# The bias of keys and values as one more product, with ScalarE copying the sums out

**Trace summary.** One profiled execution on the slowest core, in us unless ns is written; L12 is line 12 of the kernel. 1 busy time (PEld: TensorE's weight loads), 2 busy tenths in 40 slices (PEclk: granted clock), 3 DMA queues, 4 the chain that ended last, 5 costly groups with the idle time before them and its releaser, 6 DMA issues. The chain is left out here.

```text
span 581.1 us, 9284 instructions; the slowest of 8 cores (576.0 to 581.1 us)
## 1 busy us (share of the span) xinstructions
PE 510.8 (88%) x3504; PEld 287.8 (50%) x3504; DVE 429.5 (74%) x631; ACT 301.4 (52%) x460; POOL 361.8 (62%) x253
## 2 busy tenths in 40 slices
PE   2699899698989999799999899998785899999875
PEld 1587676333423544224444245443444677866653
DVE  5776396588989777858778986756169899988545
ACT  2263221575776768477766668588563323332211
POOL 2240359679899999998489671977140145666620
PEclk9999899999999999989999999999997999999878
DMA  7916913620700714200906700000030920100000
GB/s 191 294 56 230 232 45 127 144 39 1 182 2 2 200 37 104 78 0 15 223 1 150 251 1 2 1 1 1 28 81 22 257 85 19 37 2 1 0 1 36
DMA packets 30162, 46.18 MB, mean 79 GB/s; under 512 B 5443, under 2 KB 17347, under 8 KB 30118
## 3 DMA queue, kind: packets, MB, share of 16 engines
q1 hardware_dynamic: 28822, 43.36, 27.5%
q10 hardware_dynamic: 1296, 2.23, 1.1%
HBM read 33.51 MB, written 12.06 MB: 78 GB/s over the span
## 5 line engine op out<-in xcount | busy, mean ns | idle before, releaser
L688 DVE TENSOR_REDUCE nm<-score 128x2 f32<-128x1024 f32 (+3 forms) x140 | 151.7, 1112 | 37.1 <-PE score L670 21.1
L1310 ACT ACTIVATE plain<-score 128x1024 f32<-128x1024 f32 (+1 forms) x112 | 97.5, 901 | 34.9 <-PE score L1100 18.6
L1364 POOL TENSOR_TENSOR base<-base,plain 128x2048 f32<-128x2048 f32 x22 | 99.6, 4527 | 13.5 <-PE acc L1120 9.1
L1100 PE MATMUL score<-q,k 98*128 98x512 bf16 (+7 forms) x384 | 88.1, 330 | 5.8 <-DVE nm L688 2.3
L1162 DVE TENSOR_TENSOR base<-base,plain 128x1536 f32<-128x1536 f32 (+1 forms) x30 | 62.4, 2080 | 9.5 <-PE acc L1120 4.2
L1310 ACT ACTIVATE base<-score 128x1024 f32<-128x1024 f32 x48 | 48.7, 1027 | 19.8 <-PE score L1106 14.1
L670 PE MATMUL score<-k,q 48*128 48x512 bf16 (+3 forms) x336 | 49.4, 334 | 6.0 <-DVE nm L688 2.7
L1120 PE MATMUL acc<-plain,vg 128*32 128x512 f32 (+3 forms) x576 | 50.8, 464 | 1.2 <-ACT plain L1310 1.1
L1100 PEld LDWEIGHTS score<-q,k 112*128 112x128 bf16 (+1 forms) x384 | 28.3, 98 | 43.3 <-DVE nm L688 17.2
L670 PEld LDWEIGHTS score<-k,q 48*128 48x128 bf16 x336 | 13.6, 93 | 48.9 <-issue 21.2
L1466 POOL TENSOR_TENSOR m_rstd<-m_rstd,m_half 128x1 f32<-128x1 f32 x10 | 6.4, 636 | 49.0 <-DVE m_rstd L1462 49.0
(11 more groups left out here) (302 smaller groups left out, 1183.9 us busy)
## 6 DMA issues: line engine op xcount, KB each, us to landing
q<-piece_scratch SPq DMA_DIRECT2D x32, 192.0 KB, 4.7
k<-piece_scratch SPq DMA_DIRECT2D x32, 192.0 KB, 5.9
piece_scratch<-n_pieces SPq DMA_DIRECT2D x12, 256.0 KB, 3.8
piece_scratch<-raws SPq DMA_DIRECT2D x6, 512.0 KB, 4.3
raws<-in_W_in SPq DMA_DIRECT2D x4, 768.0 KB, 11.0
q<-in_query SPq DMA_DIRECT2D x8, 256.0 KB, 5.0
v_scratch<-ys ACTq DMA_DIRECT2D x8, 256.0 KB, 3.9
vg<-v_scratch SPq DMA_DIRECT2D x4, 512.0 KB, 6.6
```

The costliest lines, as they stand in the source:

```text
L688: return vec.tensor_reduce(out, src, AX.X, ALU.max, negate=True)
L1100: mm = nc.tensor.matmul(banks[x][:, y], kst[n % SLOTS][c, place_, j * P:(j + 1) * P], qst[n % SLOTS][c, place_, h * HALF + t0:(h + 1) * HA ...
L1310: nc.scalar.activation(tile_of(n, v)[:, heads[0]:heads[-1] + 1, t0:HALF].rearrange("p (b a) t -> p b a t", a=each), score[k % RING][:, :, ...
L1364: nc.gpsimd.tensor_tensor(total, total, tile_of(n, v)[:, :, t0:HALF], ALU.add)\
```

**Starting point.**

- time, median of 3 runs: 584.21 us
- profiled execution: span of its slowest core: 581.1 us
- PE busy: 510.8 us (88%)
- DVE busy: 429.5 us (74%)
- ACT busy: 301.4 us (52%)
- POOL busy: 361.8 us (62%)
- mean granted TensorE clock, cores 0 to 7: 0.970 to 0.982

**Reference program.**

```
x = x + attn_a(layernorm(x))
x = x + ffn(layernorm(x))
# attn_b(layernorm(x)); here X is that normalised input
h = layernorm(X) * ln_w + ln_b
qkv = h @ W_in + b_in              # 512 -> 3 * 512
Q, K, V = split(qkv, 3)
Q, K = rope_half(Q), rope_half(K)
A = sum over tokens of (K / norm(K)) * V
Y = (A[:, None, :] * Q) @ W_out + b_out
x = x + Y + X
x = x + ffn(layernorm(x))
```

**Patch.** The bias row of keys and values goes into a tile `bkv`, rounded: its partitions 0 to 63 hold the high half and 64 to 127 the low half of the same row. `unit64` is a 128x128 matrix whose every entry is 2/128, so that one product `unit64` by `bkv` puts high plus low into each row of the bank. Each projection of keys or values now starts with that product, as a 13th matmul. ScalarE copies the bank to SBUF where VectorE added the bias. The queries keep their addition. The halves are made in step 2 (`bhigh` on ScalarE, `blow` at the end of VectorE's list). The bias is read back by two DMAs in place of one. An unused semaphore of the first attention is dropped.

```diff
@@ -1569,7 +1568,7 @@
 
 PREP = {'pe': "turn low00 low10 low01 low11 square0 bias0 bias1 bias2 bias3 square1", 'dve': "lw0 wol0 lw9 lw7 wol1 lw1 lnbb lw11 fix0 lw2 wol2 wol3 lw5 fix1 newton0 newton1 rest newton2 newton3 addb", 'act': "onb onat woh0 woh1 hw9 hw3 hw7 hw2 woh2 hw0 hw1 woh3 filt0 filt1 root0 hw10 root1 round table", 'pool': "hw5 hw11 hw8 hw4 start hw6"}
 LOW_AT = {0: (6, 8, 3), 1: (4, 10), 2: ()}
-ORDER = {'pe': ("k out h2 turnx down0 outt gat down oproj up v", "out turnx oh h2 gat outt down0 down up k oq oproj v", "turnx oh oprod h2 turnl downl gat down up k oproj v cols oq"), 'dve': ("rest addx lw sum top stats norm tri norm2 gate keep", "addx htl ohtl top rest kv sum stats kadd gate norm norm2 qadd vadd keep", "aql htl addx top gatel sum stats ohtl kadd norm gate norm2 kv keep qadd vadd acol lowout"), 'act': ("round n1t gat uph exps grown", "n1t hth gat ohth round exps sq grown", "n1t hth ohth n1tl expsl gat wout exps sq qt grown aqh"), 'pool': ("rstd rr", "rstd summed rr krot keep", "rstd keep rr krot summed qrot")}
+ORDER = {'pe': ("k out h2 turnx down0 outt gat down oproj up v", "out turnx oh h2 gat outt down0 down up k oq oproj v", "turnx oh oprod h2 turnl downl gat down up k oproj v cols oq"), 'dve': ("rest addx lw sum top stats norm tri norm2 gate keep blow", "addx htl ohtl top rest kv sum stats gate norm norm2 qadd keep", "aql htl addx top gatel sum stats ohtl norm gate norm2 kv keep qadd acol lowout"), 'act': ("round n1t gat uph exps bhigh grown", "n1t hth gat ohth round exps kcopy sq grown vcopy", "n1t hth ohth n1tl expsl gat wout exps kcopy sq qt grown vcopy aqh"), 'pool': ("rstd rr", "rstd summed rr krot keep", "rstd keep rr krot summed qrot")}
 
 
 def step_order(engine, s):
@@ -1596,7 +1595,7 @@
         ident, bout = w["ident"], w["bout"]
         ex = Experts(nc, ctx, "m_", w)
         lnw, lnb = w["lnw"], w["lnb"]
-        bin_ = sb("bin", [P, 3 * E])
+        bq, bkv = sb("bq", [P, E]), sb("bkv", [P, 2, E], F32R)
         win, wo, wout, grown = w["win"], w["wo"], w["wout"], w["grown"]
         woh, wol = sb("woh", [P, KC, E], F32R), sb("wol", [P, KC, E], F32R)
         winh, winl = sb("winh", [P, KC, 3 * E], F32R), sb("winl", [P, KC, 3 * E], F32R)
@@ -1619,6 +1618,7 @@
         ss, rinv = sb("ss", [P, 2, 1]), sb("rinv", [P, 2, 1])
         summed = late.summed
         ones = sb("ones", [P, 1])
+        share, unit64 = sb("share", [P, 1]), sb("unit64", [P, P], F32R)
         acol = sb("acol", [P, KC])
 
         t0, t1, hl, bw, bu, b0, b1, tq = (bank(n) for n in ("t0", "t1", "hl", "bw", "bu", "b0", "b1", "tq"))
@@ -1636,6 +1636,7 @@
         s_rk, s_rq, s_grown = sem("rk"), sem("rq"), sem("grown")
         s_fold2, s_col, s_acol, s_whp = (sem(n) for n in ("fold2", "col", "acol", "whp"))
         s_brow, s_bin, s_woh, s_wol, s_lnbb = (sem(n) for n in ("brow", "bin", "woh", "wol", "lnbb"))
+        s_split = sem("split")
         s_ownh, s_ownr, s_ot, s_ohTh, s_ohTl = (sem(n) for n in ("ownh", "ownr", "ot", "ohTh", "ohTl"))
         s_wouth, s_woutl, s_aqh, s_aql = (sem(n) for n in ("wouth", "woutl", "aqh", "aql"))
         NCONST, NCONSTB, NROPED = 4, 5, 4
@@ -1697,7 +1698,10 @@
             for n in range(3):
                 sp.dma_start(bias_scr[n], b_rows[32 * n:32 * n + 1]).then_inc(s_brow, 16)
             sp.wait_ge(s_brow, 16 * 3)
-            sp.dma_start(bin_[:], bias_scr.rearrange("n o e -> o (n e)").broadcast_to([P, 3 * E])).then_inc(s_bin, 16)
+            rows = bias_scr.rearrange("n o e -> o (n e)")
+            sp.dma_start(bq[:], rows[:, 0:E].broadcast_to([P, E])).then_inc(s_bin, 16)
+            sp.dma_start(bkv[:].rearrange("p w e -> p (w e)").bitcast(F32), rows[:, E:3 * E].broadcast_to([P, 2 * E]))\
+                .then_inc(s_bin, 16)
             sp.wait_ge(s_wl, 3 * KC)
             for n in range(NROPED):
                 part = slice(n * TB // NROPED, (n + 1) * TB // NROPED)
@@ -1722,15 +1726,16 @@
         def _(pe):
             mmul = nc.tensor.matmul
 
-            def product(b, xh, xl, wh, wl, col):
+            def product(b, xh, xl, wh, wl, col, fresh=True):
                 for c in range(KC):
                     for n, (x, y) in enumerate(((xh, wh), (xl, wh), (xh, wl))):
-                        mm = mmul(b[:], x[:, c * P:(c + 1) * P], y[:, c, col:col + E], start=(c == 0 and n == 0),
+                        mm = mmul(b[:], x[:, c * P:(c + 1) * P], y[:, c, col:col + E], start=(fresh and c == 0 and n == 0),
                                   stop=(c == KC - 1 and n == 2))
                 return mm
 
             def project(t, b, part, done):
-                product(b, hTh[:, t % 2], hTl[:, t % 2], winh, winl, part * E).then_inc(done, 1)
+                mmul(b[:], unit64[:], bkv[:, part - 1], start=True, stop=False)
+                product(b, hTh[:, t % 2], hTl[:, t % 2], winh, winl, part * E, fresh=False).then_inc(done, 1)
 
             def columns():
 
@@ -1881,6 +1886,7 @@
                         if 0 <= t < NT:
                             if t == 0:
                                 pe.wait_ge(s_wl, 3 * KC)
+                                pe.wait_ge(s_split, 4)
                             pe.wait_ge(s_hTl, t + 1)
                             if t >= 1:
                                 pe.wait_ge(s_kb, t)
@@ -2075,14 +2081,11 @@
                     elif name == "stats":
                         if 0 <= second < NT:
                             second_stats(second)
-                    elif name == "kadd":
-                        if 0 <= t < NT:
-                            dve.wait_ge(s_k, t + 1)
-                            if t == 0:
-                                dve.wait_ge(s_bin, 16)
-                            if t >= 2:
-                                dve.wait_ge(s_kv, t - 1)
-                            vec.tensor_tensor(k[:, t % 2], b0[:], bin_[:, E:2 * E], ALU.add).then_inc(s_kb, 1)
+                    elif name == "blow":
+                        if s == 2:
+                            dve.wait_ge(s_split, 2)
+                            low = bkv[P // 2:P]
+                            vec.tensor_tensor(low, low.bitcast(F32), q[P // 2:P].bitcast(F32), ALU.subtract).then_inc(s_split, 1)
                     elif name == "tri":
                         if s == 1:
                             dve.wait_ge(s_const, 16 * NCONST)
@@ -2114,14 +2117,7 @@
                         if s in OWN_PROJECT_AT:
                             i = OWN_PROJECT_AT.index(s)
                             dve.wait_ge(s_q, i + 1)
-                            vec.tensor_tensor(q[:, i], tq[:], bin_[:, 0:E], ALU.add).then_inc(s_qb, 1)
-                    elif name == "vadd":
-                        if 0 <= t < NT:
-                            i = t % 2
-                            dve.wait_ge(s_v, t + 1)
-                            if t >= 2:
-                                dve.wait_ge(s_summed, t - 1)
-                            vec.tensor_tensor(v[:, i], b1[:], bin_[:, 2 * E:3 * E], ALU.add).then_inc(s_vb, 1)
+                            vec.tensor_tensor(q[:, i], tq[:], bq[:], ALU.add).then_inc(s_qb, 1)
                     elif name == "lowout":
                         for c in OUT_AT.get(s, ()):
                             low_out(c)
@@ -2209,6 +2205,26 @@
                         if s == 0:
                             act.wait_ge(s_const, 16 * NCONST)
                             nc.scalar.activation(w["up"][:], w["up"][:], ACT.Copy, scale=0.5).then_inc(s_uph, 1)
+                    elif name == "bhigh":
+                        if s == 2:
+                            act.wait_ge(s_bin, 16 * 2)
+                            act.wait_ge(ex.s_half, 3)
+                            nc.scalar.activation(unit64[:], ident[:], ACT.Identity, scale=0.0, bias=share[:]).then_inc(s_split, 1)
+                            act.wait_ge(s_fa, 4)
+                            nc.scalar.copy(q[P // 2:P].bitcast(F32R), bkv[P // 2:P].bitcast(F32)).then_inc(s_split, 1)
+                            nc.scalar.copy(bkv[0:P // 2], bkv[0:P // 2].bitcast(F32)).then_inc(s_split, 1)
+                    elif name == "kcopy":
+                        if 0 <= t < NT:
+                            act.wait_ge(s_k, t + 1)
+                            if t >= 2:
+                                act.wait_ge(s_kv, t - 1)
+                            nc.scalar.copy(k[:, t % 2], b0[:]).then_inc(s_kb, 1)
+                    elif name == "vcopy":
+                        if 0 <= t < NT:
+                            act.wait_ge(s_v, t + 1)
+                            if t >= 2:
+                                act.wait_ge(s_summed, t - 1)
+                            nc.scalar.copy(v[:, t % 2], b1[:]).then_inc(s_vb, 1)
                     elif name == "sq":
                         if 0 <= t < NT:
                             act.wait_ge(s_kb, t + 1)
@@ -2276,6 +2292,7 @@
                 else:
                     ex.pool_start(pool)
```

(6 more changed lines are left out.)

**Forecast.** The prediction took TensorE to bound the last part, from 466 us on. Products 3.7 us plus setup 1.2 us less relief 2.2 us gave +2.7 us, 586.9 us, range 584.3 to 589.0.

**Outcome.** The edit cost 0.63% of the run time.

The changed kernel takes 1.0063 times the time before (95% interval 1.0048 to 1.0077): 587.87 us against 583.39 us in the medians of 7 runs each, and by the ratio 3.7 us more (2.8 to 4.5). It is slower by 0.6%. Run once more in a later session, unaltered, it came to 1.0061 times (1.0047 to 1.0074).

What follows compares the result with a forecast made beforehand.

Steps and rivals of the forecast that it cites:

- TensorE sets the pace: Last part, from 466 us: TensorE busy 11.37 of 11.50 us per period to 512.17 us; nothing there waits for VectorE.
- sixteen products cost 3.7 us: Last part, two added TensorE matmuls per token tile, 0.233 us each: 3.7 us, all on the path.
- the setup's subtraction: Step 2, one VectorE subtraction of 1,024 elements a partition before the addition at 463.32 us: 1.2 us on the path.
- its ScalarE copies: Step 2, three ScalarE copies, made once, said to fall in ScalarE's idle time around 459 us.
- VectorE's relief: Sixteen VectorE additions of 0.69 us removed: nothing back up to 512 us, 2.2 us back from 512.2 to 543 us.
- half of 4.4 us of idle time: TensorE's idle stretches of 0.86, 1.42 and 2.13 us, 512.2 to 543 us: 2.2 us expected back; last stretch stays.
- way to the other side: Relief removes all 4.4 us idle, 1.2 us setup hides, about 1 us won at last value tile: 582.5 us; faster 0.12.
- ScalarE takes the copies without holding anyone: Last part: ScalarE, under 40% busy, takes the key and value copies, 0.59 us each, without delaying any engine.
- The sum, +2.7 us: Whole kernel: products 3.7 plus setup 1.2 minus relief 2.2 us, slower by 2.7 us; chance of slower 0.71.
- The time, 586.9 us: Whole changed kernel: predicted time 586.9 us, range 584.3 to 589.0.

**Why the prediction was right, and where its terms were off.**

The main cause of the slowdown is TensorE's sixteen added products, one matmul of 512 columns at the head of each projection of keys or values, in a stage that TensorE bounds. With such a product alone added to the kernel before, the stretch of the projections grew from 91.3 to 94.5 us; with the product alone taken out of the changed kernel, it fell from about 92.0 to 88.7 us and the loss was gone (0.9974 times the kernel before, 0.9928 to 1.0020). The second cost is the making of the bias's low half on VectorE, 1.4 us once. The gain from a freer VectorE, 2.3 to 3.0 us, does not cover the two: products less gain leave 0.5 to 0.8 us, and of the net loss that the traces place, the 1.4 us of setup are the larger part.

- **That TensorE sets the pace, and sixteen products cost 3.7 us, all on the path.** Right in kind, slightly large in size. Each takes 0.23 us in the chain, and each of four periods up to 517 us grew by 0.4 to 0.5 us. On the whole stretch the two experiments give 3.2 to 3.4 us, and cores with a granted clock of 1.00 throughout 3.6 us (91.0 against 87.4). The fourteen products ahead of the last tile cost 3.3 us where ScalarE does the copies, and 2.9 us in the kernel before, where TensorE has idle time after 512 us that can take some of it.
- **That the setup's subtraction costs 1.2 us on the path, and its ScalarE copies nothing.** Right. It took 1.22 us, with about 0.1 us more of waiting ahead of it, and the way to the first key product grew from 13.3 to 14.7 us. With the subtraction dropped and the copies kept, it was 13.3 us again.
- **That VectorE's relief gives back nothing up to 512 us and 2.2 us after it.** The place was right: with the copies on ScalarE and no product, a period up to 512 us lasted 11.5 us, as before the change. The size was somewhat too small: to take half of 4.4 us of idle time was a guess. With the two copies put back on VectorE the projections took 95.1 us instead of 92.0, of which an estimated 0.5 to 0.8 us is a lower granted clock there (0.980 against 0.985 and 0.988); with the copies on ScalarE and no product they were 2.6 us shorter than before the change, and 2.9 to 3.0 us on cores with a clock of 1.00. The sum left out the last tile, where the key and value copies also stand ahead of the sum over tokens; the prediction gave it 1 us only in its way to the other side.
- **That ScalarE takes the copies without holding anyone.** Right within 0.1 us. In the changed kernel TensorE waits for no key or value copy itself. The value copy stands twice in the chain, ahead of ScalarE's copy of a turned tile for which TensorE does wait, but that tile was ready only 0.08 us before its copy started.
- **The sum, +2.7 us.** The measured difference is 3.7 us (2.8 to 4.5), and 3.6 us (2.7 to 4.3) when run again. In the traces, the terms named give 1.4 + 0.6 = 2.0 us and, the second time, 1.4 + 0.8 = 2.2 us. The part after the sum over tokens was 0.2 and 0.7 us longer, a term that the prediction did not have; single cores of the kernel before differ by more there (23.6 to 25.2 us). That makes 2.2 and 2.9 us. What is left, 1.5 and 0.7 us, stays open. In the two profiled executions it lies ahead of this part, in code that is nearly the same in all kernels, and whose mean length varied from 449.0 to 451.1 us over the eight profiled executions, with 449.6 us for the kernel before, so single executions can't settle it. A granted clock of 0.945 in the first 100 us of the first execution is not the reason: with 0.995 the changed kernel was slower by the same amount.
- **The time, 586.9 us.** That it came within 1 us of the measured median, 587.87 us, is partly luck. It was added up from 584.21 us, the median of 3 executions; from the 583.39 us of 7 the same sum gives 586.1 us. The product term was too large by 0.1 to 0.5 us and the relief too small by up to 0.8 us, while a loss of about 1.5 us was not foreseen.
- **The strongest way to the other side, 582.5 us.** It needed the setup to hide behind the transposed tile and the relief to remove all idle time. The first did not happen, as the 13.3 us without the subtraction show. TensorE still waited 1.4 us for the transposed low half of the last tile, up to 547 us, so neither did the second.

**What to carry to other kernels.**

Work moved off a busy engine can cost more than it frees if the engine that bounds the stage has to pay for it. Here VectorE was busy for 10.34 of 11.50 us, yet one matmul of 0.23 us per projection, 3.2 to 3.6 us in all, cost more than freeing VectorE of eleven microseconds of additions gave, 2.3 to 3.0 us. Ask of each stage, not of the whole, which engine the chain runs through, and test the two halves of such a change apart: the copies on ScalarE without the product made the projections 2.6 us shorter. A small one-off preparation counts in full where its engine is on the way to the next stage's first instruction, as the 1.22 us subtraction did. And compare stretches at one granted clock before calling a difference of 1 us an effect.

**What the runs showed of the hardware.**

- On TensorE, a float32 matmul of 512 columns over 64 partitions between ones over 128 takes 0.42 us in the chain instead of 0.23, and delays the twelve that follow by another 0.19 us. Half the rows, 0.38 us more per use.
- While GpSimd ran a 2.34 us subtraction in SBUF, a VectorE multiplication of one element per partition with two SBUF inputs took 2.10 us instead of 0.16. The same subtraction took 1.22 us on VectorE, so moved to an idle GpSimd it held VectorE longer than it had kept it busy.
- While the granted clock read 0.50, matmuls of 512 columns started 0.43 us apart instead of 0.23; the twelve of one projection took 4.50 us with the clock low for the first seven, and 2.81 us at 1.00. The fall came after TensorE had waited 1.40 us; on another core that had waited as long there was none.
